# First attention reordered: logs of the chunk coefficients added to the turned scores, values as the stationary operand, chunk sums on VectorE

## What was changed

The loop goes by slots, one for each tile of 128 queries, all unrolled. In a slot TensorE makes the scores of the next tile, turns the maxima of this one (f32 transpose of a 128x16 tile), and VectorE copies them into the lesser part of the queries; a further pair of f16 matmuls then adds the maxima and the lesser parts to the scores in PSUM, ScalarE takes the exps of the 1024 scores of every row, and VectorE alone adds up each chunk's 64. Once in four tiles VectorE makes the coefficients of all chunks, ScalarE takes their logs, and they are turned and written beside the maxima into the lesser queries. The turned scores, six slots later, thus come with the logs in them, and their exps are already weighted: the values (128x64, f32) are stationary, 256 exps columns move, and the products of all eight blocks add up in PSUM; the two halves of the 512 queries go to output rows 0 to 63 and 64 to 127. The 130-column products, the three weighted copies on VectorE, GpSimd's tree, and the normalising and turning of the output go away. The output projection takes 64 rows a head in place of 128 for two. The FFN's gates are computed ahead of the slots, and keys, values and converted weights get other places in SBUF.

```diff
+        def tile_of(n):
+            return n // QT, n // T, n % QT // T, n % T
+        def slot_units(s):
+            return [2 * (s - 6), 2 * (s - 6) + 1] if 0 <= s - 6 < QT else []
+        def slot_queries(s):
+            h, i = divmod(s - 7, T)
+            return (h + 2, i // HALF) if i % HALF == 0 and 0 <= h and h + 2 < NH else None
+        LAST_SLOT = QT + 11
...
+            def leading(qi, bank):
+                act.wait_ge(q_psum, qi + 1)
+                nc.scalar.mul(qhi[qi // 2 % 3][:, qi % 2 * BANK:(qi % 2 + 1) * BANK], ps[:, bank, :],
+                              SCALE).then_inc(q_hi, 1)
+            def exp_rows(n):
+                act.wait_ge(s_full, n + 1)
+                if n >= 2:
+                    act.wait_ge(z_ready, n - 1)
+                nc.scalar.activation(e_rows[n % 2][:].rearrange("p c k -> p (c k)"),
+                                     ps[:, 2 * (n % 2):2 * (n % 2) + 2, :].rearrange("p a b -> p (a b)"),
+                                     ACT.Exp).then_inc(rows_exped, 1)
+            def exp_unit(u):
+                act.wait_ge(st_psum, u + 1)
+                if u >= RING:
+                    act.wait_ge(pv_psum, u - RING + 1)
+                nc.scalar.activation(e_turned[:, u % RING, :], ps[:, turn_bank("scores", u), :], ACT.Exp).then_inc(e_ready, 1)
+            def log_coefs(group):
+                act.wait_ge(coef_ready, group + 1)
+                if group >= 1:
+                    act.wait_ge(lz_split, group)
+                nc.scalar.activation(lz[:].rearrange("p t c -> p (t c)"), coef[:].rearrange("p t c -> p (t c)"),
+                                     ACT.Ln).then_inc(lz_ready, 1)
+            def keep_outputs(group):
+                act.wait_ge(pv_psum, (group + 1) * T)
+                nc.scalar.copy(att_turned[:, group % NG // 2, group % 2, :], ps[:, 6, 0:2 * P]).then_inc(att_ready, 1)
...
+                nc.scalar.preload_act_table_set("natural_log_exp_and_others")
+                for s in range(LAST_SLOT):
+                    units = slot_units(s)
+                    if slot_queries(s - 1):
+                        h, i = slot_queries(s - 1)
+                        qi = (b * NH + h) * 2 + i
+                        leading(qi, turn_bank("queries", qi))
+                    if s % HALF == 1 and 0 <= s - 5 < QT:
+                        log_coefs(b * NG + (s - 5) // HALF)
+                    if s % HALF == 3 and 0 <= s - 11 < QT:
+                        keep_outputs(b * NG + (s - 11) // HALF)
+                    if units:
+                        exp_unit(b * 2 * QT + units[0])
+                    if s < QT:
+                        exp_rows(b * QT + s)
+                    if units:
+                        exp_unit(b * 2 * QT + units[1])
...
+            def lesser_queries(qi, bank):
+                dve.wait_ge(q_hi, qi + 1)
+                cols = slice(qi % 2 * BANK, (qi % 2 + 1) * BANK)
+                p = qi // 2 % 3
+                nc.vector.scalar_tensor_tensor(out=q2[p][0:D, cols], in0=ps[0:D, bank, :], scalar=SCALE,
+                                               in1=qhi[p][0:D, cols], op0=ALU.mult,
+                                               op1=ALU.subtract).then_inc(q_ready, 1)
+            def maxima(n):
+                dve.wait_ge(s_psum, n + 1)
+                if n >= 2:
+                    dve.wait_ge(mt_psum, n - 1)
+                nc.vector.tensor_reduce(negm[:, n % 2, :],
+                                        ps[:, 2 * (n % 2):2 * (n % 2) + 2, :].rearrange("p a (c k) -> p (a c) k", k=D),
+                                        AX, ALU.max, negate=True).then_inc(s_max, 1)
+            def fold_maxima(n):
+                _, H, _, t = tile_of(n)
+                dve.wait_ge(mt_psum, n + 1)
+                nc.vector.tensor_scalar(q2[H % 3][MAXROWS, t * P:(t + 1) * P], ps[0:NCH, 7, 0:P], 0.25, None,
+                                        ALU.mult).then_inc(m_folded, 1)
+            def sum_chunks(n):
+                dve.wait_ge(rows_exped, n + 1)
+                nc.vector.tensor_reduce(zsum[:, n % HALF, :], e_rows[n % 2][:], AX, ALU.add).then_inc(z_ready, 1)
+            def coefs(group):
+                dve.wait_ge(z_ready, (group + 1) * HALF)
+                do(nc.vector.reciprocal(zinv[:], zsum[:]))
+                do(nc.vector.tensor_tensor(sumw[:], zsum[:], zinv[:], ALU.mult))
+                do(nc.vector.tensor_reduce(total[:], sumw[:], AX, ALU.add))
+                do(nc.vector.tensor_scalar(total[:], total[:], 1e-9, None, ALU.add))
+                do(nc.vector.reciprocal(tinv[:], total[:]))
+                do(nc.vector.tensor_tensor(sumw[:], sumw[:], zinv[:], ALU.mult))
+                if group >= 1:
+                    dve.wait_ge(lz_ready, group)
+                nc.vector.tensor_tensor(coef[:], sumw[:], wide(tinv[:], NCH), ALU.mult).then_inc(coef_ready, 1)
+            def split_logs(group):
+                dve.wait_ge(lz_ready, group + 1)
+                if group >= 1:
+                    dve.wait_ge(lz_psum, group)
+                do(nc.vector.tensor_copy(mhl[:, :, 0:16], lz[:]))
+                nc.vector.tensor_tensor(mhl[:, :, 16:32], lz[:], mhl[:, :, 0:16], ALU.subtract).then_inc(lz_split, 1)
+            def fold_logs(group):
+                dve.wait_ge(lz_psum, group + 1)
+                half = group % 2
+                nc.vector.tensor_copy(q2[group // 2 % 3][ZROWS, half * BANK:(half + 1) * BANK], lz_ps).then_inc(lz_folded, 1)
...
+                for s in range(-1, LAST_SLOT):
+                    n = b * QT + s
+                    if 0 <= s < QT:
+                        fold_maxima(n)
+                    if s + 1 < QT:
+                        maxima(n + 1)
+                    if slot_queries(s - 1):
+                        h, i = slot_queries(s - 1)
+                        qi = (b * NH + h) * 2 + i
+                        lesser_queries(qi, turn_bank("queries", qi))
+                    if s % HALF == 1 and 0 <= s - 5 < QT:
+                        split_logs(b * NG + (s - 5) // HALF)
+                    if 0 <= s - 1 < QT:
+                        sum_chunks(n - 1)
+                    if s % HALF == 0 and 0 <= s - 4 < QT:
+                        coefs(b * NG + (s - 4) // HALF)
+                    if s % HALF == 1 and 0 <= s - 5 < QT:
+                        fold_logs(b * NG + (s - 5) // HALF)
...
+            def scores(n):
+                b, H, h, t = tile_of(n)
+                if n >= 2:
+                    pe.wait_ge(rows_exped, n - 1)
+                if t % HALF == 0:
+                    pe.wait_ge(q_ready, H * 2 + t // HALF + 1)
+                for i in range(W1B):
+                    last = nc.tensor.matmul(ps[:, 2 * (n % 2) + i, :], qhi[H % 3][:, t * P:(t + 1) * P],
+                                            keys[b % 2][:, h // REP, i * BANK:(i + 1) * BANK], start=True, stop=True)
+                last.then_inc(s_psum, 1)
+            def turn_maxima(n):
+                pe.wait_ge(s_max, n + 1)
+                if n >= 1:
+                    pe.wait_ge(m_folded, n)
+                if n >= 6 and (n - 6) % HALF == 0:
+                    pe.wait_ge(lz_folded, (n - 6) // HALF + 1)
+                nc.tensor.transpose(ps[0:NCH, 7, 0:P], negm[:, n % 2, :], ident[:]).then_inc(mt_psum, 1)
+            def less_maxima(n):
+                b, H, h, t = tile_of(n)
+                pe.wait_ge(m_folded, n + 1)
+                for i in range(W1B):
+                    last = nc.tensor.matmul(ps[:, 2 * (n % 2) + i, :], q2[H % 3][0:D + 32, t * P:(t + 1) * P],
+                                            keys2[b % 2][0:D + 32, h // REP, i * BANK:(i + 1) * BANK],
+                                            start=False, stop=True, skip_group_check=True)
+                last.then_inc(s_full, 1)
+            def turn_logs(group):
+                pe.wait_ge(lz_split, group + 1)
+                pe.wait_ge(m_folded, min(group * HALF + 6, (group // NG + 1) * QT))
+                for i in range(HALF):
+                    last = nc.tensor.transpose(lz_ps[:, i * P:(i + 1) * P], mhl[:, i, :], ident_f16[:])
+                last.then_inc(lz_psum, 1)
+            def turned_scores(u):
+                group, blk = u // T, u % T
+                b, H, g, half = group // NG, group // 2, group % NG // 2 // REP, group % 2
+                if blk == 0:
+                    pe.wait_ge(lz_folded, group + 1)
+                turn = turn_of["scores", u]
+                turn_free(turn)
+                dst = ps[:, 4 + turn % 2, :]
+                cols = slice(half * BANK, (half + 1) * BANK)
+                nc.tensor.matmul(dst, keys[b % 2][:, g, blk * P:(blk + 1) * P], qhi[H % 3][:, cols], start=True, stop=False)
+                nc.tensor.matmul(dst, keys2[b % 2][:, g, blk * P:(blk + 1) * P], q2[H % 3][:, cols], start=False,
+                                 stop=True).then_inc(st_psum, 1)
+            def weigh_values(u):
+                group, blk = u // T, u % T
```

(202 more changed lines are left out.)

424 lines of the change are left out of this document (86 added, 338 removed).

## The computation

```python
h = dynamic_conv(norm(x))                        # 3 taps, gated by a mean
q, k, v = h @ w_q.T, h @ w_k.T, h @ w_v.T        # q: 16 heads, k and v: 4, each repeated 4 times
scores = einsum('bhqd,bhckd->bhcqk', q, kc) * scale
w = softmax(scores, axis=-1)                     # inside each chunk of 64 keys
chunk_out = einsum('bhcqk,bhckd->bhcqd', w, vc)
sum_w = w.sum(axis=-1, keepdims=True)
combined = (chunk_out * sum_w).sum(axis=2)       # over the 16 chunks
out = combined / (sum_w.sum(axis=2) + 1e-9)
return out @ w_o.T
```

## The kernel as it stood

| | us |
|---|---|
| time, median of 3 | 3558.88 (3549.91 to 3560.75) |
| the profiled execution: span | 3570.2 |
| its own busy times: PE | 3161.9 (89%) |
| DVE | 2779.2 (78%) |
| ACT | 1692.0 (47%) |
| POOL | 1647.4 (46%) |

### Profiler output for the unedited kernel

The page is one execution under the profiler, slowest core; times in us unless marked ns, Lnnn a source line. Parts: engine busy times, 40 slices in busy tenths (PEclk is TensorE's granted clock), DMA queues, the critical chain, the costliest instruction groups (busy, mean ns, idle before and its releaser), DMA issues.

```text
span 3570.2 us, 71096 instructions
## 1 busy us (share of the span) xinstructions
PE 3161.9 (89%) x21776; PEld 2279.2 (64%) x21776; DVE 2779.2 (78%) x6051; ACT 1692.0 (47%) x3391; POOL 1647.4 (46%) x2465
## 2 busy tenths in 40 slices
PE   4999898899899898899899989759999898989898
PEld 2666666666666666666666666656776575757567
DVE  5889898598899498899678989857888564747465
ACT  4444444444443444344444444348888454545444
POOL 2578777377777277787557777600000000000000
PEclk9999999999999999999999999969999899999999
DMA  2000000000000000000000000010000000000000
GB/s 57 7 1 0 1 1 1 8 1 1 1 1 1 8 1 1 1 0 1 1 1 2 1 2 1 1 53 1 0 0 1 1 0 6 0 6 0 6 0 6
DMA packets 25381, 16.36 MB, mean 5 GB/s; under 512 B 7821, under 2 KB 23201, under 8 KB 25121
## 3 DMA queue, kind: packets, MB, share of 16 engines
q1 hardware_dynamic: 25120, 13.43, 1.4%
HBM read 11.33 MB, written 2.10 MB: 4 GB/s over the span
## 4 chain that ended last, share of the span: by engine, by line
PE 69%; DVE 23%; issue 6%; ACT 2%; DVEq 0%; POOL 0%; ACTq 0%; POOLq 0%
PE ps L1205 21%; PE ps L1437 6%; PE ps L1150 4%; PE ps L1151 4%; PE ps L1130 4%; DVE negm L801 4%; PE ps L1369 3%; DVE coef L828 2%; DVE negm L981 2%; PE ps L1378 2%; DVE weighted L832 2%; DVE weighted L834 2%; DVE zinv L824 2%; PE ps L1124 2%; PE ps L1269 2%
## 5 line engine op out<-in xcount | busy, mean ns | idle before, releaser
L1205 PEld LDWEIGHTS ps<-vcur,big 128*128 128x128 f32 x8192 | 996.5, 192 | 281.9 <-DVE weighted L832 193.9
L1205 PE MATMUL ps<-vcur,big 128*128 128x130 f32 x8192 | 1032.2, 279 | 154.7 <-DVE weighted L832 130.0
L540 ACT ACTIVATE big<-ps 128x512 f32<-128x512 f32 x1024 | 549.2, 597 | 874.5 <-PE ps L1151 874.1
L428 POOL TENSOR_TENSOR weighted<-weighted 128x512 f32<-128x512 f32 x512 | 654.0, 1277 | 372.9 <-DVE weighted L836 372.9
L801 DVE TENSOR_REDUCE negm<-ps 128x16 f32<-128x1024 f32 x512 | 622.3, 1215 | 98.6 <-PE ps L1130 98.6
L1150 PE MATMUL ps<-qhi,kst 128*128 128x512 f16 x1024 | 390.9, 382 | 21.5 <-ACT big L540 16.5
L1151 PE MATMUL ps<-q,kst 128*128 128x512 f16 x1024 | 389.9, 381 | 0.0
L430 POOL TENSOR_TENSOR weighted<-weighted 128x256 f32<-128x256 f32 x512 | 370.6, 724 | 40.2
L454 POOL COPY wq_dup<-wt 128x64 f32 (+1 forms) x32 | 7.5, 236 | 679.0 <-PE ps L1369 679.0
L1130 PE MATMUL ps<-kst,qhi 128*128 (+1 forms) x1024 | 308.6, 383 | 3.2 <-ACT big L548 3.2
L1437 PEld LDWEIGHTS ps<-vbd,big 128*128 128x128 f32 x2304 | 284.4, 192 | 41.3 <-issue 28.7
(11 more groups left out here) (220 smaller groups left out, 5638.6 us busy)
## 6 DMA issues: line engine op xcount, KB each, us to landing
x_sb<-in_L_attn_hidden_states SPq DMA_DIRECT2D x4, 512.0 KB, 6.2
big<-in_L_ffn_w SPq DMA_DIRECT2D x1, 2048.0 KB, 8.4
out_x<-x_sb SPq DMA_DIRECT2D x4, 512.0 KB, 3.2
w1e<-in_L_ffn_W SPq DMA_DIRECT2D x4, 256.0 KB
w2e<-in_L_ffn_W SPq DMA_DIRECT2D x4, 256.0 KB
big<-in_L_attn_Wqkv SPq DMA_DIRECT2D x1, 768.0 KB, 7.4
big<-in_L_attn_w_q SPq DMA_DIRECT2D x1, 512.0 KB, 6.9
big<-in_L_attn_w_o SPq DMA_DIRECT2D x1, 512.0 KB, 5.4
```

Of the source, the lines that this page charges most:

```text
L428: nc.gpsimd.tensor_tensor(w[:, 0:8, :], w[:, 0:8, :], w[:, 8:16, :], ALU.add).then_inc(tree_step, 1)
L540: nc.scalar.activation(big1[:, half, blk, :], ps[:, UNIT_BANK[half][blk], :], ACT.Exp).then_inc(e_ready, 1)
L1205: last = nc.tensor.matmul(ps[:, bank, bass.ds(place * OC, OC)], big1[:, t // HALF, blk, bass.ds(t % HALF * P, P)], vcur[:, blk, :], start= ...
```

## On the chip

The edit cost 3.2% of the run time.

The changed kernel takes 3673.95 us (3664.3 to 3675.11) against 3557.65 us: the ratio is 1.0322, 95% interval 1.0304 to 1.0340, so it is 3.2% slower. The forecast was 3470 us.

The account below looks back on a forecast made before the run. VectorE was taken to bound the slot at 3.65 us with waits: 122 slots, 445 us, plus some 95 us, 540 us a sequence for 566. Four sequences save about 100 us, less some 10 for weights: 3470 us, range 3370 to 3700.

Parts of the forecast that it names:

- a second reduction of about 1.2 us: VectorE's slot: a second 1024-column reduction is added, about 1.2 us, estimated from the first.
- VectorE's work, forecast at 3.5 us a tile: VectorE's slot: two reductions of about 1.2 us, 0.25 us for maxima, once-in-four small steps of 3.4 us: about 3.5 us.
- TensorE's work, forecast at 3.0 us a tile: TensorE's slot: f16 matmuls 1.74 us, transposes and queries 0.4 us, value products 0.86 us with halves together: 3.0 us.
- the two halves of the value products run together: TensorE's four 256-column f32 products: halves write separate output rows and run together, 0.86 us instead of 1.7 us.
- The rival named in the prediction: Halves one after the other: TensorE's 3.9 us becomes 4.1 us a slot with waits, about 3690 us; 0.33 for slower overall.
- About 95 us of beginning, ramp, drain and output a sequence: Outside the 122 full slots, each sequence spends some 95 us on its ends, an estimate.
- "With waits in the loop of fold, scores and exps, 3.65 us" a tile: Attention slot: VectorE's about 3.5 us bounds it and waits bring it to 3.65 us, 445 us for 122 full slots.

## Afterwards

### Why the prediction was wrong

The main cause: in the changed kernel VectorE and TensorE wait for each other in every tile, with one tile's lead, and the work that comes once in four tiles stands in places where the other engine waits for it. VectorE's fold of the maxima (its copy of the turned maxima into the lesser queries) needs TensorE's transposes of the same slot (the stretch of the loop for one tile), and TensorE's next matmuls need the fold. A tile takes 4.12 us (3.84 us before), of which VectorE's own work is 3.53 us and 0.59 us is waiting. With every instruction kept and only the order changed (coefficients over two slots, lesser queries ahead of the maxima in a slot of their own, logs a slot later and split ahead of the maxima), this reordered kernel took 3508.07 us, 166 us less than as it was changed (uncertain by some 8 us, by which the kernel before itself differed between the timings), and 1.6% less than the kernel before timed beside it (ratio 0.9842, 0.9826 to 0.9858). The logs' split ahead of the maxima gave 65 of the 166 us; the other moves were made together, and what each gave alone was not measured. The clock is not the cause: in the loop of the changed kernel it was granted at 1.00 (200 to 600 us; 0.99 before).

- That the three weighted copies and GpSimd's tree go, and that a second reduction of about 1.2 us comes: right. It takes 1.21 us; GpSimd falls from 1647.4 to 72.4 us.
- VectorE's work, forecast at 3.5 us a tile: right, 3.53 us by its timeline.
- TensorE's work, forecast at 3.0 us a tile: too small. It is 3.47 us (16.47 us for four tiles less 2.58 us of waits), near VectorE's 3.53, so VectorE alone does not bound the slot, as the forecast had it: the plain slot and the one with the query projection take as long as TensorE's own work, 3.08 and 4.02 us.
- That the two halves of the value products run together: right. Eight instructions start in pairs, about 0.22 us from pair to pair, and take 1.01 us to the next matmul's start; four such products one after the other would be 1.7 us by the 0.43 us that one took before. The Trainium skill, "TensorEngine Tiling (Array Packing)", Key Properties, says that different tiles can execute weight loads and matmuls in parallel; the trace agrees, for 64-column halves in f32. The rival named in the prediction, the halves one after the other at about 3690 us, is thus near the measured 3674 us for a cause that the trace rules out; that the time lies inside the stated range, 3370 to 3700 us, is luck.
- About 95 us of beginning, ramp, drain and output a sequence: near. By the starts of the output projection a sequence takes 590 us on the mean ((2435.7 - 14.6 - 652.5) / 3, 14.6 us being one such stretch); 122 slots of 4.12 us are 503 of it, and 87 are left.
- "With waits in the loop of fold, scores and exps, 3.65 us" a tile: this step failed. It gave waiting 0.15 us over the average of VectorE's work, and it measured 0.59 us. The 0.47 us between 3.65 and 4.12, in 122 slots of four sequences, are 229 us; the ends, 87 for 95 us, take some 32 back, which leaves 197 us against the 204 us between 3470 and 3674. The average was the wrong start: in a group of four tiles the slots are 3.08 (plain), 4.02 (query projection), 5.32 (lesser queries and coefficients) and 4.05 us (logs). In the second VectorE waits 1.36 us for transposes behind the query projection; in the third TensorE waits 1.24 us for the lesser queries and then 0.77 us for the fold behind 2 us of coefficients; in the fourth it waits 0.57 us for the split logs. The longer of the two engines' own work in each slot, 3.08, 4.02, 5.32 and 3.48 us, adds up to 15.90 us; with these last 0.57 us it is the 16.47 measured.
- Neither engine's amount of work sets the time. With half of each chunk sum left out, 270 us of VectorE's work, 76 us came back; with half of each value product left out, some 0.4 us of TensorE's work a tile or 200 us, 33 us; with the coefficients left out, 1.85 us in every fourth slot or some 230 us, 117 us. The rest turned into waiting for the other engine, and in the run with half value products into a lower clock too: where its clock stayed at 1.00, four tiles took 15.66 us, 0.81 us less, for 1.7 us of work taken away.

What was not tried is a longer lead (two tiles of maxima between the engines); how much of the 0.88 us that VectorE still waits in four tiles of the reordered kernel would go with it stays open.

### What to carry to other kernels

Where two engines hand each tile back and forth with a lead of one tile, add up the longer of the two for every slot, not the longer of the two averages: work that comes once in four tiles counts in full in the slot where it stands. Add to that what one engine waits for the other inside a slot (0.57 us for the logs here). Give each slot its share of the rare work, and issue first what the other engine waits for. Rare work of both engines can stand in one slot: the reordered kernel has TensorE's query projection and the logs in one of 4.35 us, and is the faster. A row of idle time ahead of the same small instruction on one engine, while the other waits for that instruction's result, is the sign of it: TensorE at 84% and VectorE at 83% here, and slower than with both at 91%.

### What the runs showed of the hardware

With less work for TensorE its clock fell. In the kernel whose value products move 128 in place of 256 columns, as the one execution recorded shows it, the granted clock was 0.94 over 140 to 580 us, inside the loop, against 1.00 in the changed kernel over the same stretch, and the f16 matmuls of some slots start 0.42 to 0.43 us apart in place of 0.22. Of 105 groups of four tiles in the middle of its sequences 44 take 15.66 us at a granted clock of 1.00, and 61 take 16.7 to 17.0 us at 0.90. One of each (window, its length, busy time of PE, PEld, DVE, ACT and POOL, granted clock, DMA):

```profile
1015.33:1030.99 15.66, 12.40 (x74) 4.95 (x74) 13.65 (x24) 9.40 (x15) 0.00 (x0) 1.00 0.00 0
...
1047.84:1064.71 16.87, 13.76 (x74) 5.50 (x74) 13.66 (x24) 9.46 (x15) 0.00 (x0) 0.90 0.00 1
```

In TensorE's timeline of the second (start, length, instruction):

```profile
1052.05 0.63 PE L1129 MATMUL ps<-qhi,big 128*128 128x512 f16 x1
1052.47 0.63 PE L1130 MATMUL ps<-q,big 128*128 128x512 f16 x1
...
1055.59 0.38 PE L1129 MATMUL ps<-qhi,big 128*128 128x512 f16 x1
1055.81 0.38 PE L1130 MATMUL ps<-q,big 128*128 128x512 f16 x1
```

The first pair is at 1.2 GHz (0.50 granted over 1051.00 to 1053.76 us), the second at 2.4 GHz (1.00 over 1055.04 to 1057.10 us). A slow group takes on the mean 16.84 us, 1.18 us more than a fast one; 61 of them come to some 70 us, an estimate, and that is most of what lies between the 33 us that came back and the 100 us that 0.81 us in each of 124 groups would be. A kernel that leaves TensorE waiting can thus pay twice. The changed kernel, with TensorE busy 84% in 1000 to 1100 us, did not pay it, and the reordered one, at 92% there, did not either: both were granted 1.00 in that stretch.
